# Two 64-token attention layers and their feeds as one list of eight tiles per engine, and the division of the softmax on GpSimd

### What does this kernel compute?

```python
def _layer(x, wqkv, qs, ksc, wo, lg, lb, w1, b1, w2, b2):    # 8 heads of 64, window of 64 tokens
    h = shift_token(x)                       # the upper half of the columns comes from the token before
    q, k, v = split(h @ wqkv)                # 128 -> 3 x 512
    q, k = rotary_xpos(l2norm(q) * qs, l2norm(k) * ksc)
    o = local_attention(q, k, v)             # softmax over 128 keys: own window and the one before
    x = x + o @ wo
    h = shift_token(x)
    h = layernorm(h) * lg + lb
    a, g = split(h @ w1 + b1)
    return x + (a * gelu(g)) @ w2 + b2

x = x + attn_a(layernorm(x))
x = x + ffn(layernorm(x))                    # ffn: two _layer, one after the other
x = x + attn_b(layernorm(x))
x = x + ffn(layernorm(x))
x = x + attn_c(layernorm(x))
...
```

### What was edited?

A pair becomes one stage, with one list of steps per engine for eight tiles (four of each layer) that also holds the feed ahead of it, the one between the layers and the one behind it, all by tile. A step waits only for the steps whose results or buffers it needs. The copies of the feeds out of PSUM move from VectorE to ScalarE, and the product of the exponentials with their reciprocal sums moves from VectorE to GpSimd. Some temporaries of the gated half get places of their own. The orders of the steps are new as well.

```diff
@@ the lists: one for both layers (u = 4 * layer + tile; x_turn and refeed 8 to 11 are the next stage's feed); excerpt
-            "tensor": "project 0, project_v 0, project 1, project 2, turn_over 0, ... down 0, out 3, down 1, shift 3, turn_h 2, gates 2, turn_h 3, gates 3, down 2, down 3",
+            "tensor": "x_turn 0, project 0, project_v 0, x_turn 1, ... down 0, gates 1, turn_h 2, mix 3, gates 2, out 3, down 1, shift 3, x_turn 4, down 2, x_turn 5,
+                project 4, turn_h 3, x_turn 6, gates 3, project 5, down 3, project_v 4, project 6, turn_over 4, x_turn 7, ... x_turn 8, x_turn 9, down 7, x_turn 10, x_turn 11",
-            "pool": "k_parts 0, k_parts 1, k_parts 2, k_parts 3, ones 0, h_root 0, h_root 1, h_root 2, h_root 3"}
+            "pool": "x_root 0, x_root 1, x_root 2, x_root 3, clear 0, k_parts 0, k_parts 1, k_parts 2, scale 0, k_parts 3, scale 1, h_root 0, scale 2, h_root 1,
+                scale 3, h_root 2, h_root 3, k_parts 4, k_parts 5, k_parts 6, scale 4, k_parts 7, scale 5, scale 6, h_root 4, ... x_root 8, ... x_root 11"}
@@ the arena: gelu, gates' product, normed tile and its turned copy get places of their own
-                     ("v", TILES * 512), ("vb", TILES * 512), ("p", 2 * 1024), ("pT", 2 * 1024), ("oT", 2 * 512)])
+                     ("v", TILES * 512), ("vb", TILES * 512), ("p", 2 * 1024), ("pT", 2 * 1024), ("oT", 2 * 512),
+                     ("u", 2 * 384), ("gelu", 2 * 384), ("hn", 2 * 128), ("fT", 2 * 128), ("xn", 2 * 128)])
@@ VectorE: the division is left to GpSimd
-                def scale(j, b, done):
-                    done("exp", j)
+                def reciprocals(u, b, done):
+                    done("exp", u)
                     eng.reciprocal(stat(0, RZ + 8 * b, 8), stat(0, Z + 8 * b, 8)).then_inc(signals["reciprocal"], 1)
-                    done("reciprocal", j)
-                    eng.tensor_tensor(heads(two("p", b, 1024), 8), heads(two("p", b, 1024), 8), over(stat(0, RZ + 8 * b, 8), 8, KEYS), ALU.mult).then_inc(signals["scaled"], 1)
@@ GpSimd
+                def scale(u, b, done):
+                    done("reciprocal", u)
+                    eng.tensor_tensor(heads(two("p", b, 1024), 8), heads(two("p", b, 1024), 8), over(stat(0, RZ + 8 * b, 8), 8, KEYS), ALU.mult).then_inc(signals["scaled"], 1)
+                def x_root(u, b, done):
+                    j = u % TILES
+                    done("x_steps", x_steps_of(u) - 1)
+                    eng.tensor_tensor(stat(0, XVAR + j), stat(0, XVAR + j), minus_half[:, 0:1], ALU.pow).then_inc(signals["x_root"], 1)
@@ VectorE: feeds by tile
+                def x_stats(u, b, done):
+                    j = u % TILES
+                    if u >= LAST_FEED:
+                        done("h_added", u - TILES)
+                        x_step(eng.tensor_tensor(x[:, j, :], x[:, j, :], hs[:, j, :], ALU.add))
+                        done("x_steps", x_steps[0] - 1)
+                    x_step(eng.bn_stats(stat(0, XSTATS + 6 * b, 6), x[:, j, :]))
+                    done("x_steps", x_steps[0] - 1)
+                    x_step(eng.bn_aggr(stat(0, XMEAN + 2 * j, 2), stat(0, XSTATS + 6 * b, 6)))
+                    done("x_steps", x_steps[0] - 1)
+                    x_step(eng.tensor_scalar(stat(0, XVAR + j), stat(0, XMEAN + 2 * j + 1), LN_EPS, None, ALU.add))
+                def x_norm(u, b, done):
...
+                    eng.tensor_scalar(xn_of(b) if u >= LAST_FEED else hs[:, j, :], x[:, j, :], stat(0, XMEAN + 2 * j), stat(0, XVAR + j), ALU.subtract, ALU.mult)\
+                        .then_inc(signals["x_normed"], 1)
@@ ScalarE: it copies the turned tile from PSUM
+                def refeed(u, b, done):
+                    at = T * (u % TILES)
+                    done("x_turned", u)
+                    if u >= LAST_FEED:
+                        eng.activation(feedT[:, 0, at:at + T], x_bank(u), ACT.Copy).then_inc(slot_free, 1)
+                    else:
+                        n = min(T, N - at - 1)
+                        eng.activation(feedT[0:64, 0, at:at + T], x_bank(u)[0:64, :], ACT.Copy)
+                        eng.activation(feedT[64:128, 0, at + 1:at + 1 + n], x_bank(u)[64:128, 0:n], ACT.Copy).then_inc(signals["refed"], 1)
@@ TensorE
+                def x_turn(u, b, done):
+                    phase, j = divmod(u, TILES)
+                    if phase != 1:
+                        done("x_normed", feed_place(u))
+                    else:
+                        done("h_added", j)
+                    if phase:
+                        done("o_kept" if j < 2 else "added", TILES * phase - 2 + b)
+                    eng.transpose(x_bank(u), xn_of(b) if u >= LAST_FEED else hs[:, j, :], eye).then_inc(signals["x_turned"], 1)
@@ the program
-        ffn0 = lambda n: [(Feed("window"), n), (Window(0, False), 2 * n), (Feed("again"), n), (Window(1, True), 2 * n + 1)]
-            *ffn0(0),
-            (Feed("plain"), 1), (State(), 0),
-            *ffn0(1),
-            (Feed("plain"), 2), (Causal(), 0),
+            (Window(), 0), (State(), 0),
+            (Window(), 1), (Causal(), 0),
```

More of the change, by code:

```diff
@@ L601, in hybrid_layers @@
         WINDOW_ORDER = {
[L602 to L605, removed]
@@ L614, in hybrid_layers @@
+            "pool": "x_root 0, x_root 1, x_root 2, x_root 3, clear 0, k_parts 0, k_parts 1, k_parts 2, scale 0, k_parts 3, scale 1, h_root 0, scale 2, h_root 1, "
+                "scale 3, h_root 2, h_root 3, k_parts 4, k_parts 5, k_parts 6, scale 4, k_parts 7, scale 5, scale 6, h_root 4, h_root 5, scale 7, h_root 6, "
+                "h_root 7, x_root 8, x_root 9, x_root 10, x_root 11"}
         KEYS = 2 * WINDOW
-        window_counts = {k: TILES for k in (
+        FRONT_STEPS, BACK_STEPS, LAST_FEED = 3, 4, DEPTH * TILES
@@ L622, in hybrid_layers @@
         GPART = [(0, 128), (128, 128), (256, HID - 256)]
-        u_of = lambda b: wcv(0, "raw")[:, 384 * b:384 * b + 384]
-        g_of = lambda b: wcv(0, "raw")[:, 768 + 384 * b:768 + 384 * b + 384]
-        normed_of = lambda b: wcv(0, "raw")[:, 1536 + 128 * b:1536 + 128 * b + 128]
+        u_of = lambda b: two("u", b, 384)
+        g_of = lambda b: two("gelu", b, 384)
+        normed_of = lambda b: two("hn", b, 128)
+        fT_of = lambda b: two("fT", b, 128)
+        xn_of = lambda b: two("xn", b, 128)
@@ L636, in hybrid_layers, with x_steps_of, rope, last @@
+        def x_steps_of(u):
+            return FRONT_STEPS * (u + 1) if u < TILES else FRONT_STEPS * TILES + BACK_STEPS * (u + 1 - LAST_FEED)
         class Window(Stage):
             counts = window_counts
[L639 to L643, removed]
+            def rope(self, u, n, a, b):
+                return turnt[:, u // TILES, u % TILES, n, a:b].unsqueeze(1).broadcast_to([128, WIN_H, b - a])
+            def last(self, u):
+                return u // TILES * TILES + TILES - 1
@@ L655, in vector, with parts @@
             def vector(self, eng, run, base):
-                def parts(j, b, done):
+                def parts(u, b, done):
                     raw, q, t_ = heads(two("raw", b, 1024)[:, 0:512], 8), heads(two("q", b), 8), heads(wcv(0, "t"), 8)
[L658 to L663, removed]
@@ L665, in square_sum @@
-                def square_sum(j, b, done):
-                    done("squared", j)
-                    done("k_normed", j - 2)
+                    done("q_raw", u)
+                    done("qk_transposed", u - 2)
+                    done("q_turned", u - 1)
+                    eng.tensor_tensor(t_[:, :, 0:32], raw[:, :, 32:64], self.rope(u, 1, 0, 32), ALU.mult)
+                    eng.tensor_tensor(t_[:, :, 32:64], raw[:, :, 0:32], self.rope(u, 1, 32, 64), ALU.mult)
+                    eng.tensor_tensor(q, raw, self.rope(u, 0, 0, 64), ALU.mult).then_inc(signals["q_parts"], 1)
@@ L668, in square_sum, with q_turn @@
+                def square_sum(u, b, done):
+                    done("squared", u)
+                    done("k_normed", u - 2)
                     eng.tensor_reduce(stat(0, SQUARE + 16 * b, 16), heads(wcv(0, "sq"), 16), AX.X, ALU.add).then_inc(signals["sum_kept"], 1)
-                    done("sum_kept", j)
+                    done("sum_kept", u)
                     eng.tensor_scalar(stat(0, SQUARE + 16 * b, 16), stat(0, SQUARE + 16 * b, 16), 1e-24, None, ALU.max).then_inc(signals["floored"], 1)
-                def q_turn(j, b, done):
-                    done("q_parts", j)
+                def q_turn(u, b, done):
+                    done("q_parts", u)
@@ L694, in keep_q, with maximum @@
                     eng.tensor_copy(two("qT", b), bank(0, 3)).then_inc(signals["q_kept"], 1)
-                def maximum(j, b, done):
-                    done("similar", j)
-                    done("exp", j - 2)
+                def maximum(u, b, done):
+                    done("similar", u)
+                    done("exp", u - 2)
```

(182 more changed lines are left out.)

169 lines of the change are left out of this document (80 added, 89 removed), and 16 rows, old and new, of the table WINDOW_ORDER.

### Where does the old version spend its time?

The page is one execution under the profiler, slowest core; times in us unless marked ns, Lnnn a source line. Parts: engine busy times, 40 slices in busy tenths (PEclk is TensorE's granted clock), DMA queues, the critical chain, the costliest instruction groups (busy, mean ns, idle before and its releaser), DMA issues. The chain is left out here.

```text
span 724.8 us, 19882 instructions; the slowest of 8 cores (717.6 to 724.8 us)
## 1 busy us (share of the span) xinstructions
PE 484.3 (67%) x8188; PEld 356.9 (49%) x8188; DVE 529.8 (73%) x1506; ACT 317.4 (44%) x872; POOL 185.2 (26%) x259
## 2 busy tenths in 40 slices
PE   3798557776777466787667758994545658985144
PEld 1595225652567132466246634663234558984014
DVE  4987699858975439975798665785875684496886
ACT  2533346625754005752575336774142554322114
POOL 4902432016400117301540010001100525252110
PEclk9999788996899658899789976998666775555566
DMA  6018000000000000000000000000000000000000
GB/s 185 2 26 266 13 1 1 1 1 0 1 2 1 0 0 1 0 2 1 0 2 2 1 0 1 2 2 1 1 0 1 0 2 2 0 0 0 0 0 14
DMA packets 4686, 9.80 MB, mean 14 GB/s; under 512 B 786, under 2 KB 2580, under 8 KB 4500
## 3 DMA queue, kind: packets, MB, share of 16 engines
q1 hardware_dynamic: 4628, 9.04, 4.3%
HBM read 8.78 MB, written 0.26 MB: 12 GB/s over the span
## 5 line engine op out<-in xcount | busy, mean ns | idle before, releaser
L1880 PE MATMUL P<-turnt,wqkv 32*32 32x17 f32 x3840 | 58.1, 209 | 4.5 <-issue 4.5
L1880 PEld LDWEIGHTS P<-turnt,wqkv 32*32 32x32 f32 x3840 | 57.1, 149 | 4.8 <-issue 4.8
L237 POOL TENSOR_TENSOR small<-small,minus_half 128x4 f32<-128x4 f32 x11 | 11.2, 1014 | 152.3 <-DVE small L1001 144.1
L803 ACT ACTIVATE arena<-P,small 128x128 f32<-128x128 f32 x128 | 44.9, 380 | 5.4 <-DVE small L699 5.2
L1863 PE MATMUL P<-feedT,gwa 128*128 128x128 f32 x136 | 25.7, 376 | 16.5 <-DVE arena L1718 15.9
L1105 PE MATMUL P<-masks,arena 128*128 128x128 f32 x40 | 10.1, 402 | 39.4 <-DVE arena L1007 19.3
L854 POOL TENSOR_TENSOR small<-small,minus_half 128x1 f32<-128x1 f32 x16 | 9.0, 562 | 106.9 <-DVE small L724 106.9
L1316 ACT ACTIVATE arena<-P,small 128x128 f32<-128x128 f32 (+3 forms) x64 | 30.1, 524 | 13.4 <-DVE small L1243 13.1
L668 DVE TENSOR_REDUCE small<-arena 128x16 f32<-128x1024 f32 x16 | 19.4, 1211 | 22.3 <-ACT arena L776 22.3
L1734 DVE STREAM_TRANSPOSE wqkv<-arena 128x512 f32<-128x512 f32 x30 | 20.7, 701 | 19.8 <-PE P L1880 17.3
L769 ACT ACTIVATE arena<-P 128x512 f32<-128x512 f32 x16 | 9.4, 586 | 56.2 <-PE P L862 56.2
(11 more groups left out here) (342 smaller groups left out, 1520.2 us busy)
## 6 DMA issues: line engine op xcount, KB each, us to landing
wqkv<-in_L_ffn_wqkv SPq DMA_DIRECT2D x1, 1536.0 KB, 6.7
gwa<-in_gates_a SPq DMA_DIRECT2D x1, 1088.0 KB, 13.3
turnt<-in_rope SPq DMA_DIRECT2D x2, 512.0 KB, 9.9
w<-in_L_ffn_w SPq DMA_DIRECT2D x1, 682.0 KB, 9.1
fw<-in_routed_w SPq DMA_DIRECT2D x2, 320.0 KB
bf_tables<-in_bf_tables SPq DMA_DIRECT2D x1, 544.0 KB, 8.1
wwo<-in_window_wo SPq DMA_DIRECT2D x1, 512.0 KB, 7.5
masks<-in_masks SPq DMA_DIRECT2D x1, 384.0 KB, 4.1
```

What stands on the lines that cost most here:

```text
L803: ins = eng.activation(two("p", b, 1024)[:, KEYS * h:KEYS * h + KEYS], bank(0, 4 + 2 * b + h // 4)[:, KEYS * (h % 4):KEYS * (h % 4) + KEYS ...
L1880: ins = eng.matmul(bank_[rows, b], ring_gates[rows, k, TILE_BLOCKS * a + b], ring_factor[rows, k, TILE_BLOCKS * a + b], start=False, stop= ...
```

### How fast was the old version?

| | |
|---|---|
| time, median of 3 runs | 727.86 us (726.78 to 728.68) |
| the profiled execution | 726.87 us, its span on the slowest core 724.8 us |
| spans of the eight cores | 717.6 to 724.8 us, mean granted TensorE clock 0.78 to 0.795 |
| VectorE (DVE) busy | 529.8 us, 73% |
| TensorE (PE) busy | 484.3 us, 67% |
| ScalarE (ACT) busy | 317.4 us, 44% |
| GpSimd (POOL) busy | 185.2 us, 26% |

### What did the forecast say?

VectorE was taken to bound the pairs with all tiles in flight, one tile's chain where a layer fills or drains. 31 us gained less 6 for the division, 25 us, gave 703 us, 8 times in 10 between 691 and 716.

### Faster or slower?

Change in run time: -4.3%.

The changed kernel takes 696.27 us (median of 4, 695.21 to 698.46) against 728.27 us (median of 4, 726.78 to 729.51): ratio 0.9565, 95% interval 0.9536 to 0.9595, some 32 us less. The forecast was 703 us, 691 to 716.

What follows compares the result with a forecast made beforehand.

Steps and rivals of the forecast that it cites:

- The bound: In the pairs of 64-token layers: VectorE with all four tiles in flight, one tile's chain where a layer fills or drains.
- The seam between the layers: Between a pair's two layers: one list runs the second's first tiles under the first's last, 11 us a pair gained.
- The feed ahead: Before a pair, about 6 us from statistics to first projection: becomes a chain by tile on shorter operations, 1.5 us gained.
- The feed behind: After a pair, 236.4 to 241.4 us with a 1.13 us wait for GpSimd: overlaps in part, 3 us gained.
- The copies moved to ScalarE: Copies moved to ScalarE were claimed to be nearly free.
- The division: Moved to GpSimd: tile's chain about 1.5 us longer, VectorE wins nothing; costs 1.5 us a layer, 6 us in all.
- Stretching beside GpSimd: VectorE's operations lengthen while GpSimd works: the product with the norms takes 1.64 us against 0.69 us.
- the way to 737 us: Every tile pays: 16 times 1.5 us latency and 1 us stretching, 40 us against 31; slower had chance 0.07.
- The list's term: Seam and feeds before and behind a pair together: 15.5 us a pair, 31 us in all gained.

### Why the prediction held, and where its sum was off

**The outcome.** The kernel became 32 us faster for two causes that work together: one list lets the second layer's tiles run under the end of the first layer's, and in that fuller list VectorE is relieved of the softmax's division. On the scale of 728.3 us for the kernel before, the list with the division left on VectorE took 711.5 us (16.8 less), the division moved to GpSimd in the separate stages 731.7 us (3.4 more, not clear of noise), both together 696.6 us (31.7 less). So some 18 of the 32 us come only with both. That it is the overlap of the layers shows in the changed kernel with all steps of the first layer before those of the second: it lost 20 of the 32 us. What the list is worth depends on where the division stands: 16.8 us with it on VectorE, 28.8 us with it left out of both kernels, 35.1 us with it on GpSimd in both.

**The bound, VectorE with all tiles in flight and one tile's chain at the ends of a layer: shown in part.** Leaving the product out of the kernel before, 16 times 1.23 us of VectorE's time, brought 6.5 us (4.6 to 8.3) of 19.6: the load counts for a third. In the list the same product on VectorE costs 18.5 us of the slowest core's time. There VectorE sets the pace far more: averaged over the eight cores, moving the product took 5.9 us of VectorE's busy time from the first pair, and the pair became 5.2 us shorter.

**The seam between the layers, put at 11 us a pair: near.** With all steps of the first layer put before the second's, and only the orders changed, the kernel took 715.95 us, 20 us more than the changed one, so 10 us a pair. The traces of the slowest cores show 8.0 us between the first pair's first projection and its last addition, net of the division. The reason given, that all tiles had to end and be fed together, is half of it: in the run with the layers in turn no barrier was left, and VectorE was idle 6.07 us before the second layer's first sum of squares all the same.

**The feed ahead, put at 1.5 us: too low.** From its first statistics to the first projection it takes 3.1 us instead of 6.2. **The feed behind, put at 3 us: right**, 2.6 us by the traces. The copies moved to ScalarE, put at nearly nothing, and the feeds by tile came with the list and were not tried alone.

**The division, put at 6 us lost: the step that failed.** It rested on an estimated 2.7 us for 1,024 elements on GpSimd, about double the 1.3 to 1.8 us for 512. The kernel before has a product of that size in another stage, also with a broadcast factor, in 1.94 us, and the new one takes 1.95 us. GpSimd's groups in the kernel before (busy, mean ns):

```profile
L842 POOL TENSOR_TENSOR arena<-arena 128x512 f32<-128x512 f32 x16 | 22.8, 1427 | 1.3
L840 POOL TENSOR_TENSOR arena<-arena,turnt 128x512 f32<-128x512 f32 x16 | 22.3, 1395 | 0.0
...
L1833 POOL TENSOR_TENSOR arena<-arena 128x1024 f32<-128x1024 f32 x8 | 15.5, 1938 | 0.0
```

So the tile's chain grew by 0.7 us and not 1.5. The Trainium skill, "GPSIMD Engine Reference", section 3.1, gives about 2.6 cycles of 1.2 GHz an element for two inputs, an estimate of 2.2 us for 1,024; the trace's 1.95 us decides.

The forecast also held that VectorE wins nothing by it. That is true of separate stages (the move alone: ratio 1.0046, 0.9997 to 1.0094), and fails in the list: with the product put back on VectorE there, the kernel took 709.32 us instead of 696.27. Of these 13 us about 5 stand between cores at a like granted TensorE clock (697.3 against 692.3 us on average over cores at 0.78 or more, 721.1 us in the kernel before); the other 8 came with a lower clock, which 19 of the 32 core times of that kernel show (four executions, eight cores) and none of the changed kernel's. Why the clock is granted less often there was not tried.

**Stretching beside GpSimd: real, but cheaper than feared.** Just after the product starts on GpSimd (first fence), VectorE starts a product of 128 columns (second fence) whose like takes 0.28 us elsewhere:

```profile
131.04 2.02 POOL L921 TENSOR_TENSOR arena<-arena,small 128x1024 f32<-128x1024 f32 x1 [0.26 <-DVE small L733]
```

```profile
131.23 1.92 DVE L2214 TENSOR_SCALAR fw<-fw,ffn_columns 128x128 f32<-128x128 f32 x1
```

It ends at 133.15 us, GpSimd at 133.06: VectorE was blocked until GpSimd was done. The Trainium skill, "SBUF — State Buffer", section "Who interferes with whom", says that the two share one pair of ports, that `tensor_scalar` can run in a mode that takes both of VectorE's pairs, and that in such a mode the later of the two fully blocks for the whole instruction; the trace agrees, with 1.92 against 0.28 us. The same section says that `tensor_reduce` never contends on trn2. The trace agrees: the sum of squares (L697), a reduction of a tensor in SBUF, takes 1.17 to 1.22 us in all 16 places, four of them beside this product. With 3.6 us for all 16 products in the list (uncertain by 3 us), latency and stretching together, the way to 737 us, where every tile pays 2.5 us and the sum 40, is refuted.

**The total.** Forecast: 31 us for the list less 6 for the division, 25 us. Measured in that order: 16.8 us for the list with the division still on VectorE, and 14.9 us gained by moving it, 32 us. The list's term was some 14 us too large and the division's some 21 us too small, and these errors cancel but for 7 us. That the sum came within 7 us is luck in part: the 31 us are near what the list brings once VectorE no longer has the product (28.8 us without it), and the forecast had held that taking it from VectorE wins nothing.

### What carries over to other kernels?

Where stages are separate, look first at the end of one and the start of the next (here VectorE was busy 2.10 of 8 us), and interleave the steps, as dropping the barrier alone left the wait of 6 us. The worth of moving an operation to an idle engine depends on how full the timeline is: the same move brought nothing in separate stages and 13 to 15 us once they were merged, so price it in the structure it will live in, and price two changes together as well as one by one. And before scaling a duration by size, search the trace for the same form at the full size.

### What did the runs show of the hardware?

GpSimd's product took 1.90 us at best for 1,024 elements a partition, and its product of the same kind (L908, a broadcast factor too) 1.25 us for 512: twice the size is half again the time. A single-input VectorE operation between SBUF tensors (128 columns) was held up by one GpSimd product and took 1.92 us instead of 0.28 us; I had not expected it of an operation with a single tensor input. In one and the same execution, cores running the same program differed by 13 us with the mean granted TensorE clock at 0.765 and 0.793; on the slower one TensorE was busy 120.42 us of the first pair's 160, on the faster 114.35 us.
